# Attention of a language-model tower reordered, and its one-hot masks formed from 16-bit operands with the columns innermost

## The edit

The one-hot masks are compared in bf16 (`steps`, `pos_bf`) and stored with the eight columns of a group innermost. TensorE's list is reordered: fill, counts, scores, products for the last query, values. The late counts are spread over the small groups and written to another bank. ScalarE makes six of eight scaled copies of a small group (before, four), GpSimd two (before, four); the first group's four are one VectorE operation. Copies of the large groups are interleaved with the copies out and the weight splits. The big fill of `compact_rows` waits for the weight loads, and the first chunk fetches its rows two steps later.

```diff
@@ sync
             sp.wait_ge(ld_keep, 16)
+            for i in range(2):
+                sp.wait_ge(ld_gu[i], 16)
             sp.dma_start(rows_dram.rearrange("(p r) d -> p r d", p=P),
@@ tensor
             pe.wait_ge(ones_set, 1)
-            fill(8, bank[3])
+            fill(18, bank[3])
...
-            fill(3, bank[3])
             pe.wait_ge(xnT_sb, 1)
...
+            def early_counts(i):
+                pe.wait_ge(hot_early, i + 1)
+                for b in range(GB * i, GB * (i + 1)):
+                    for r in range(2):
+                        last = mm(bank[0][HW * r:HW * (r + 1), b:b + 1], hot_small[:, i, :, b % GB], ones_bf, start=True, stop=True)
...
             queries_keys(2)
             scores(0)
             queries_keys(3)
-            scores(1)
-
             pe.wait_ge(score_exp, 1)
-            for i in range(G1):
...
+            for i in range(3):
+                early_counts(i)
...
+            scores(1)
+            for i in range(3, G1 - 1):
+                early_counts(i)
...
+            def late_counts(i):
...
+                for b in range(GB * i, GB * (i + 1)):
+                    last = mm(bank[1][0:w, b:b + 1], onehot(i)[:, :, b - GB * i], ones_bf, start=True, stop=True)
...
             for g in range(G1):
-                pe.wait_ge(cvs_act, g + 1)
                 pe.wait_ge(cvs_pool, g + 1)
+                if g == 0:
+                    pe.wait_ge(cvs_dve, 1)
+                else:
+                    pe.wait_ge(cvs_act, g)
...
-                if g == 4:
-                    pe.wait_ge(vb_sb, 1)
...
-                            mm(bank[0][0:w, b:b + 1], onehot(i)[:, b - GB * i, :], ones_bf, start=True, stop=True)
...
+                if g < G1 - 1:
+                    for i in COUNT_AFTER.get(g, ()):
+                        late_counts(i)
@@ scalar
+            A(steps, iota.unsqueeze(2).to_broadcast([P, P, GB]), ACT.Copy).then_inc(steps_set, 1)
...
             def cv_small_part(g):
                 after(act, us_ps, 4 * (g - 1))
-                for i in range(4):
+                for i in range(6):
...
             for g in range(G1, NG - 1):
-                if g + 2 < NG and g > G1 - 1:
-                    cv_part(g + 2)
-                for i in {7: (1,), 8: (2,), 9: (3,), 10: (4,), 11: (5,)}.get(g, ()):
-                    weights_high(i)
-                columns_out(g)
+                slot = 0
+                for _ in columns_out(g):
+                    if g + 2 < NG and slot < 3:
+                        cv_part(g + 2, 2 * slot, min(5, 2 * slot + 2))
+                    if slot == 2 and g < G1 + 4:
+                        weights_high(3 + g - G1)
+                    slot += 1
@@ vector
-                V.tensor_tensor(onehot(i), iota[:, 0:w].unsqueeze(1).to_broadcast([P, GB, w]),
-                                pos[:, cols].unsqueeze(2).to_broadcast([P, GB, w]), ALU.is_equal).then_inc(hot_dve, 1)
+                V.tensor_tensor(onehot(i), steps[:, 0:w, :],
+                                pos_bf[:, cols].unsqueeze(1).to_broadcast([P, w, GB]), ALU.is_equal).then_inc(hot_dve, 1)
...
+            V.tensor_tensor(cv_small[:, 0, 0:4, :], v_small.unsqueeze(1).to_broadcast([P, 4, P]),
+                            count[:, 0:4].unsqueeze(2).to_broadcast([P, 4, P]), ALU.mult).then_inc(cvs_dve, 1)
...
                     if p == 0:
+                        softmax_turn(c, par)
+                    if p == 0 and not first:
                         softmax_in(c, par)
                     hidden(c, 2 * p)
+                    if first and p == 0:
+                        softmax_in(c, par)
@@ gpsimd
-                for i in range(4, GB):
+                for i in range(6 if g else 4, GB):
...
-                        if j < CT:
-                            rows(j)
+                        if j in range(2 * first, 2 * first + CT):
+                            rows(j - 2 * first)
```

More of the change, by code:

```diff
@@ L137 @@
 HOT_POOL = [NG - 1]
+HOT_AFTER = {0: (7, 8), 1: (9,), 2: (10,), 3: (11, 12), 4: (13,), 5: (14,)}
+COUNT_AFTER = {2: (7, 8), 3: (9, 10), 4: (11, 12), 5: (13,), 6: (14, 15)}
+NM = GB * (G1 + 2)
 HOT_DVE = [i for i in range(G1, NG) if i not in HOT_POOL]
@@ L154 @@
 assert AT_O + W_DN <= AT_DN and AT_DN + FB * D <= AT_GU2 and AT_GU2 + HALF <= 2 * ROWS - D - P
-assert AT_SCORES + H * NPOS <= AT_O
+AT_IOTA = AT_SCORES + H * NPOS
+AT_POS = AT_IOTA + P
+assert AT_POS + NB // 2 <= AT_O
+AT_STEPS = HOT_AT[NG - 1] + GB * P // 2
+assert AT_STEPS + GB * P // 2 <= AT_GU1
 def tower(nc, x, table, consts, rows_of, w_qk, w_v, b_qk, b_v, b_o, w_ffn, out):
@@ L228, in tower @@
         w_v_sb = part(region, 4368, K, D)
-        cst = part(region, 4880, C_ALL - C_KEEP)
+        cst = part(region, 4880, C_ALL - C_COL)
         b_v_sb = part(region, 5328, D)
@@ L249, in tower @@
         Qd = part(region, 10320, QUADS, H)
[L250 to L253, removed]
+        col = cst[:, 0:NB]
+        off = cst[:, C_OFF - C_COL:C_OFF - C_COL + NB]
+        head_mask = cst[:, C_HEAD - C_COL:C_HEAD - C_COL + QUADS * H].rearrange("p (g h) -> p g h", g=QUADS)
         flat = ctxT[:, :, :].rearrange("p k r -> p (k r)")
-        hot_small = flat[:, 0:NE * HW // 2].bitcast(BF16).rearrange("p (b q) -> p b q", b=NE)
+        hot_small = flat[:, 0:NE * HW // 2].bitcast(BF16).rearrange("p (g q b) -> p g q b", g=G1, b=GB)
+        steps = flat[:, AT_STEPS:AT_STEPS + GB * P // 2].bitcast(BF16).rearrange("p (q b) -> p q b", b=GB)
+        pos_bf = flat[:, AT_POS:AT_POS + NB // 2].bitcast(BF16)
         def onehot(i):
             n = GB * hot_width(i) // 2
-            return flat[:, HOT_AT[i]:HOT_AT[i] + n].bitcast(BF16).rearrange("p (b q) -> p b q", b=GB)
+            return flat[:, HOT_AT[i]:HOT_AT[i] + n].bitcast(BF16).rearrange("p (q b) -> p q b", b=GB)
+        iota = flat[:, AT_IOTA:AT_IOTA + P]
         es_flat = flat[:, AT_SCORES:AT_SCORES + H * NPOS]
@@ L331, in tower @@
         biased_stored = sem("biased_stored")
-        xnT_ps, xnT_sb, bq_sb, qk_ps, qk_sb, v_ps, v_small_sb, v_sb, vb_sb = (
-            sem(n) for n in ("xnT_ps", "xnT_sb", "bq_sb", "qk_ps", "qk_sb", "v_ps", "v_small_sb", "v_sb", "vb_sb"))
+        xnT_ps, xnT_sb, bq_sb, qk_ps, qk_sb, v_small_ps, v_ps, v_small_sb, v_sb, vb_sb = (
+            sem(n) for n in ("xnT_ps", "xnT_sb", "bq_sb", "qk_ps", "qk_sb", "v_small_ps", "v_ps", "v_small_sb", "v_sb", "vb_sb"))
         qd_ready, score_ps, score_max, score_exp = (
@@ L535, in _ @@
                 for k in range(K):
[L536 to L540, removed]
+                    last = mm(bank[1][HW * r:HW * (r + 1), 0:P], xnT[:, k, 0:HW],
+                              w_v_sb[:, k, :].rearrange("p (s q d) -> p s q d", s=2, q=2)[:, :, r, :], start=(k == 0), stop=(k == K - 1))
@@ new lines, in _, with values @@
+                last.then_inc(v_small_ps, 1)
+            scores(1)
+            for i in range(3, G1 - 1):
+                early_counts(i)
+            pe.wait_ge(qd_ready, 1)
+            for g in range(QUADS):
+                last = mm(bank[0][0:H, HW:HW + NPOS], Qd[:, g, :], kT[:, g, 0:NPOS], start=(g == 0), stop=(g == QUADS - 1))
+            last.then_inc(q129_ps, 1)
+            early_counts(G1 - 1)
+            def values():
+                for k in range(K):
+                    last = mm(bank[1][:, D:2 * D], xnT[:, k, 0:P], w_v_sb[:, k, :], start=(k == 0), stop=(k == K - 1))
+                last.then_inc(v_ps, 1)
@@ new lines, in last_value, with last_key @@
+            def last_value():
+                pe.wait_ge(v_sb, 1)
+                for k in range(K):
+                    last = mm(bank[1][0:H, D:2 * D], xnT[:, k, P:P + 1].to_broadcast([P, H]), w_v_sb[:, k, :],
+                              start=(k == 0), stop=(k == K - 1))
+                last.then_inc(vb_ps, 1)
+            def last_key():
+                pe.wait_ge(q129_exp, 1)
+                nc.tensor.transpose(bank[0][0:H, 0:P], Es[:, :, P], ident).then_inc(etk_ps, 1)
+                nc.tensor.transpose(bank[0][:, P:P + H], E129[:, 0:P], ident[0:H, 0:H]).then_inc(etk_ps, 1)
@@ new lines, in late_counts @@
+            def late_counts(i):
+                if i in HOT_POOL:
+                    pe.wait_ge(hot_pool, HOT_POOL.index(i) + 1)
+                else:
+                    pe.wait_ge(hot_dve, HOT_DVE.index(i) + 1)
+                w = hot_width(i)
+                for b in range(GB * i, GB * (i + 1)):
+                    last = mm(bank[1][0:w, b:b + 1], onehot(i)[:, :, b - GB * i], ones_bf, start=True, stop=True)
+                if i == NG - 1:
+                    last = mm(bank[1][0:H, 256:257], is129.to_broadcast([P, H]), ones_bf, start=True, stop=True)
+                if i in (G1 + 1, NG - 1):
+                    last.then_inc(count_ps, 1)
@@ L550, in _ @@
             turn(bank[3], range(4, 8), 0)
[L552 to L559, removed]
             pe.wait_ge(score_exp, 6)
@@ L569, in small_heads @@
```

(187 more changed lines are left out.)

58 lines of the change are left out of this document (34 added, 24 removed).

## The program it belongs to

```python
h = table[positions(tokens)]                       # (128, 128, 256)
h = h + out_proj(attention(layernorm(h)))          # 16 heads of 16; batch = column x head
x = layernorm(h)
scores = softmax(x @ router_w); topk_w, topk_idx = top_k(scores, 6)   # 8 experts, F = 128
h = h + sum_k(topk_w * expert_k(x)) + shared_glu(x)                   # silu(x@wg) * (x@wu) @ wd
```

## Baseline

| what | before |
|---|---|
| median of 3 runs | 904.66 us (904.51 to 906.7) |
| profiled execution, its own time | 907.06 us |
| its span in the trace | 905.3 us |
| TensorE busy | 884.4 us (98%) |
| TensorE share of the chain that ended last | 94% |
| ScalarE share of it | 3% |
| VectorE busy | 704.0 us (78%) |
| GpSimd busy | 544.4 us (60%) |

### Profiler output for the unedited kernel

The page is one execution under the profiler, slowest core; times in us unless marked ns, Lnnn a source line. Parts: engine busy times, 40 slices in busy tenths (PEclk is TensorE's granted clock), DMA queues, the critical chain, the costliest instruction groups (busy, mean ns, idle before and its releaser), DMA issues.

```text
span 905.3 us, 17970 instructions
## 1 busy us (share of the span) xinstructions
PE 884.4 (98%) x6367; PEld 853.9 (94%) x6367; DVE 704.0 (78%) x1733; ACT 323.9 (36%) x720; POOL 544.4 (60%) x580
## 2 busy tenths in 40 slices
PE   7798999999999999999999999999999999999998
PEld 5698989999999999999999999999999999999998
DVE  4847777878878878778788788788787787887875
ACT  3548533233233332332333333333333323323232
POOL 5844653666666566566566666665665665666643
PEclk9989999999999999999999999999999999999999
DMA  8900010121221221222212212212212122122122
GB/s 321 357 2 1 18 31 7 47 81 47 83 76 47 83 71 53 84 54 69 88 38 81 81 46 82 75 51 82 71 54 82 42 83 82 43 82 77 47 70 72
DMA packets 33277, 66.96 MB, mean 74 GB/s; under 512 B 4706, under 2 KB 23652, under 8 KB 32804
## 3 DMA queue, kind: packets, MB, share of 16 engines
q1 hardware_dynamic: 23300, 39.77, 11.8%
q0 software_dynamic: 9312, 25.44, 10.8%
q10 hardware_dynamic: 576, 0.59, 0.2%
HBM read 31.96 MB, written 33.82 MB: 73 GB/s over the span
## 4 chain that ended last, share of the span: by engine, by line
PE 94%; ACT 3%; DVE 1%; issue 1%; POOL 0%; DMA 0%; SPq 0%; DVEq 0%; POOLq 0%
PE psum L660 28%; PE psum L662 27%; PE psum L661 27%; PE psum L779 2%; PE psum L692 2%; PE psum L647 1%; ACT region L921 1%; PE psum L590 1%; PE psum L605 1%; PE psum L702 1%; PE psum L704 1%; PE psum L502 1%; PE psum L627 1%; PE psum L634 0%; ACT wgu_hi L949 0%
## 5 line engine op out<-in xcount | busy, mean ns | idle before, releaser
L1468 POOL TENSOR_TENSOR hid_lo<-region,hid_hi 128x384 fp32r<-128x384 f32 x220 | 223.7, 1017 | 242.8 <-ACT hid_hi L1007 242.1
L660 PE MATMUL psum<-xT_hi,wgu_hi 128*128 128x384 f32 x880 | 296.0, 336 | 0.0
L661 PE MATMUL psum<-xT_lo,wgu_hi 128*128 128x384 f32 x880 | 295.6, 336 | 0.0
L662 PE MATMUL psum<-xT_hi,wgu_lo 128*128 128x384 f32 x880 | 295.5, 336 | 0.0
L1007 ACT ACTIVATE hid_hi<-region 128x384 fp32r<-128x384 f32 x220 | 115.7, 526 | 411.4 <-DVE region L1305 399.6
L660 PE MATMUL psum<-wdn_hi,hid_hi 128*128 128x256 f32 x660 | 192.6, 292 | 2.0 <-POOL hid_lo L1468 1.4
L662 PE MATMUL psum<-wdn_hi,hid_lo 128*128 128x256 f32 x660 | 186.0, 282 | 0.0
L661 PE MATMUL psum<-wdn_lo,hid_hi 128*128 128x256 f32 x660 | 185.8, 281 | 0.0
L660 PEld LDWEIGHTS psum<-xT_hi,wgu_hi 128*128 128x128 f32 x880 | 165.9, 188 | 0.3 <-ACT ctxT L971 0.3
L661 PEld LDWEIGHTS psum<-xT_lo,wgu_hi 128*128 128x128 f32 x880 | 165.9, 188 | 0.0
L662 PEld LDWEIGHTS psum<-xT_hi,wgu_lo 128*128 128x128 f32 x880 | 165.2, 188 | 0.0
(11 more groups left out here) (190 smaller groups left out, 1052.8 us busy)
## 6 DMA issues: line engine op xcount, KB each, us to landing
out<-region SPq DMA_DIRECT2D x20, 768.0 KB, 3.3
compact_rows<-keep SPq DMA_DIRECT2D x1, 8448.0 KB, 34.4
compact_rows<-region SPq DMA_DIRECT2D x21, 256.0 KB, 2.1
ctxT<-in_w_ffn SPq DMA_DIRECT2D x3, 1280.0 KB, 11.8
compact_rows<-region SPq DMA_DIRECT2D x21, 128.0 KB, 1.7
region<-compact_rows,out_idx POOLq DMA_INDIRECT x125, 3.3
region<-biased_rows,table_idx POOLq DMA_INDIRECT x66, 2.8
region<-in_w_qk SPq DMA_DIRECT2D x2, 512.0 KB, 8.4
```

The costliest lines, as they stand in the source:

```text
L660: mm(o, lhs[0], rhs[0], start=start, stop=False)
L661: mm(o, lhs[0], rhs[1], start=False, stop=False)
L662: return mm(o, lhs[1], rhs[0], start=False, stop=stop)
L1468: G.tensor_tensor(hid_lo[:, slot, :], hid[:, j % 2, :], hid_hi[:, slot, :].bitcast(F32), ALU.subtract).then_inc(hlo_done, 1)
```

## Forecast, written ahead of the run

The prediction took TensorE's waits and half-clock time in attention, the first 126 us, as what moves the time. Gains of 6 us (small groups), 3 (large groups), 1 (fill), 2 (first small group) and 1 (first chunk) sum to 13 us: 891.5 us, range 884 to 899.

## Timing with the edit

Slower: a run takes 1.3% more time than it did.

The changed kernel is slower: 917.23 us, median of 4 runs (914.37 to 919.44), against 905.1 us (904.51 to 906.7). The ratio is 1.0129, with a 95% interval of 1.0092 to 1.0167.

A forecast was written before the change was run, and what follows sets the result against it.

The forecast's parts named there:

- 2.3 to 3 us of counts at full clock: Small groups: the 72 late counts, 4.67 us before at clock 0.50, were to take 2.3 to 3 us.
- The way to a slower kernel: Counts' mask loads, step of eight elements: three times as long, about 13 us, near 910 us; slower by over 0.3%: 0.07.
- VectorE's masks take about half as long: Small groups: VectorE's late masks, 6.9 us before, should take about half with 16-bit operands.
- 3 us for the start and the first small group: Start of attention: 1 us from the steady fill, 2 us from the first small group's copy on VectorE.
- The microsecond for the steady fill: Start of attention: the steady fill keeps TensorE warm and gives 1 us.
- 6 us in the small groups: Seven small groups, 24.2 us from 30.66 us to the sums, fall to 17 to 18 us; 6 us taken off.
- TensorE would then set the pace: Small groups: TensorE takes about 2.1 us a group with transposes, plus the counts, 17 to 18 us.
- 3 us in the large groups: Large groups: splitting and spreading ScalarE's copies, behind which TensorE stood still, gives 3 us over all groups.
- 1 us in the first chunk: First expert chunk: the later row fetches and softmax give 1 us.

## Review

### Why the prediction was wrong

The forecast was 891.5 us (884 to 899); measured were 917.23 us. The main cause is that each count of the changed kernel loads its one-hot mask with a step of eight 16-bit elements, 16 bytes, from one weight to the next. With everything of the change in place but contiguous loads from the same buffer (the counts are then other numbers), the kernel took 894.98 us; with the masks of before put back, 897.08 us; with the new masks alone in the kernel before, 916.33 us.

- **The step that failed** is the term "2.3 to 3 us of counts at full clock" for the small groups. It assumed that a count costs what it did. The 72 late counts took 10.6 us, and the 112 early ones, for which the sum had no term, 7.2 us in place of 2.0. With the masks of before in the new order they took 3.5 us (0.68 + 0.81 + 0.88 + 0.54 + 0.55) and 2.3 us. The counts themselves therefore took 7.2 + 10.6 - 2.3 - 3.5 = 12 us more.
- **The way to a slower kernel** was named, a load three times as long, 13 us, near 910 us, and given 0.07. The size of the loads was right: 63 ns against 19 ns for an early count. The other half of that case, that clock and waits would stay, failed, and so the time was 917.2 us and not 910. The chance was far too low for a layout that had no row in the trace.
- **The clock was the other half of the loss.** The mean granted clock of the profiled executions was 0.987, against 0.992 before and 0.998 with the masks of before, that is 24, 14 and 4 us at 1.2 GHz. Where counts with wider streams (64 columns early, 128 late) kept the mean clock at 1.000, two executions took 905.05 and 905.59 us. So, as an estimate, of the 22 us between 917.2 us and 895.0 us about 10 come with the loads alone and about 12 with the time at half clock. (The counts took 12 us more by themselves; the 10 us are what reached the end.) That the stepped counts bring more time at half clock is shown: the changed kernel's executions had mean clocks of 0.980 to 0.987, those with contiguous loads in the same order 0.998 to 1.000. The clock also fell with contiguous loads: it stood at 0.50 from 46 to 50 us in the kernel before, and with contiguous loads in the new order the products behind the first late counts took 1.72 us in place of 1.10. What exactly sets a fall off isn't shown: streaming 64 columns per count took 7 us off, but the falls still came, in other places from one execution to the next.
- **VectorE's masks take about half as long**: right in size for the late ones, 6.9 to 3.9 us (0.56 of before). In the old order VectorE had no part in the chain that ended last around them, and the new masks alone cost 11 us. In the new order they may be worth 2 us: contiguous loads from the new masks gave 894.98 us, the old masks 897.08 us, with ranges that meet (up to 896.1, from 895.85 us). The traces fit that: with the old masks TensorE waited 2.4 us for VectorE from 26 to 56 us (1.07, 1.00 and 0.37), with the new ones and contiguous loads 0.5 us.
- **3 us for the start and the first small group**: right in number without the stepped loads, partly by luck. With the masks of before the first product started at 25.86 us in place of 28.77 us, 2.9 us earlier. But two sets of value products, which had stood ahead of it with 2.08 and 1.02 us, now ran behind it. The microsecond for the steady fill came in some executions only: behind the fill TensorE waited 1.7 to 2.1 us for the first weights of queries and keys to land, and the 24 products behind that wait took 2.92 us in the changed kernel and with contiguous loads, 4.57 us with the masks of before (the clock was 0.50 from 12 to 14 us) and 3.89 us in the kernel before.
- **6 us in the small groups**: too much. With the masks of before they ran to the sums in 23.7 us in place of 26.0 us, 2.3 us less. (The forecast counted from 30.66 us, which is the second group's first product; the first group's came at 28.77 us.) GpSimd had been relieved as forecast (22.5 to 10.0 us). But TensorE took over the value products, now 1.13 and 1.04 us, and it did not set the pace: from the first group's products to the sums it waited 4.4 us in all (0.69, 1.07, 1.30, 1.00 and 0.37), hardly less than the 4.5 us before (0.79, 0.43, 1.37 and 1.89). The longest two were 1.30 us behind the exponential of the last query and 1.07 us behind VectorE. "TensorE would then set the pace" left these out.
- **3 us in the large groups, 1 us in the first chunk**: for the large groups the mechanism was right and the size near. With the masks of before it took 59.8 us in place of 63.8 us from the sums to the first turn of normalised rows, 4.0 us less. ScalarE's copies hardly held TensorE any more: it waited 0.3 us for them from 58 to 126 us, in place of 5.0 us. Behind that, the span gained 0.5 us more, half of what was forecast for the first chunk.

Everything but the masks thus brought 8 us of the 13 forecast, and the layout of the masks took 20.

The Trainium skill bears on the loads. Its page "SBUF — State Buffer", under "Door 1: The DMA port swizzle (why `[64,N]` ≈ `[32,N]`)", says that SBUF has 16-byte lines and that each access that crosses to a new line pays a penalty; a step of eight bf16 elements is just such a line per weight. This case's runs agree: 63 ns against 19 ns for a mask 64 wide. No other step was run, so they do not show that the line is the reason. By that rule the step should have been priced, not left to a rival.

### What to carry to other kernels

Whoever turns a layout round to speed up the engine that writes it must price the engine that reads it, TensorE's weight load above all: here 3 us of VectorE, worth about 2 us of the kernel's time at most, were bought with 12 us of TensorE's counts and more time at half clock. The stepped loads of these one-column products cost twice, once directly and once in the granted clock of the work that followed, so look at the clock of the stretch behind a batch of one-column products. Where no row of the trace shows the access pattern that a change brings in, widen the range and give the rival a real chance.

### What the runs showed of the hardware

- The stepped loads hardly depended on TensorE's clock. The 16 counts with masks of 82 and 90 columns took 2.75 us at a granted clock of 0.50 (each streaming 64 columns) and 2.75 us where the clock was 1.00 down to 0.81 (streaming 128). Loaded contiguously, the 72 late counts took 4.86 us in the kernel before, mostly at 0.50, and 3.5 us at 1.00 in the new order with the masks of before.
- A mask of 128 columns loads faster than one of 114: stepped 1.14 us / 16 = 71 ns against 1.65 us / 8 = 206 ns a count, contiguous 34 ns against 68 ns. The Trainium skill, "TensorE: Matmul & The Clock Gate", "Weight-path perf modes — Fast Weight Load (FWL) and DoubleRow", states that the fast weight load is on for 128 weights that aren't FP32, packed or strided; the runs fit that. Padding the masks of 66 to 114 columns to 128 wasn't tried.
- Streaming 64 or 128 columns in place of one left the counts' own time as it was (48 early counts with 64 columns in 3.07 us against 3.04 us; 16 late ones with 128 columns in 2.75 us against 2.70 us).
